# Row-max tiles of attention as one even stream, 14 places ahead, through two PSUM banks

### What does this kernel compute?

```python
# x: (2, 1024, 256); 16 heads of 16, 4 key/value heads
att = einsum('bhqd,bhkd->bhqk', q, k) * scale + alibi + causal
att = softmax(att)
y = einsum('bhqk,bhkd->bhqd', att, v) ... @ Wo
x = layernorm(x + y)
# router, top-1 expert: up * silu(gate), down; plus shared expert
x = layernorm(x + ffn(x))
```

### Which lines change?

The row-max tiles of units 1 to 7 become one stream. The turned maxima of unit u-1 take the third place in the stream of unit u, behind two tiles of unit u (`LEAD`). TensorE puts 14 places of the stream in front of the first scores (`AHEAD`) and keeps that distance, so that step u works through the rest of unit u+1 and the first 14 places of unit u+2. The nine groups of a step carry four or five places each (`LOTS`): one after the first half of the scores, two after the second half, in front of the weighted sum, and one or two behind it. The first group's scores of the next unit move to the last group of a step, ahead of its last weighted sum. Banks alternate by the place in the stream. The hardware loops of TensorE and VectorE over the units are unrolled. The order of accumulation in the weighted sums' banks is marked by position in place of by key block.

```diff
@@ -65,7 +65,15 @@
 
 def prob_group(s):
 
-    return [(j, 0, j, s) if s <= j else (j, 1, NQ - 1 - j, s - j - 1) for j in range(4)]
+    tiles = []
+    for j in range(4):
+        if s <= j:
+            tiles.append((j, 0, j, s, s == 0, s == j))
+        else:
+            qi, i, at = NQ - 1 - j, s - j - 1, NQ - 2 - 2 * j
+            kb = i if i < at else qi if i == at else i - 1
+            tiles.append((j, 1, qi, kb, i == 0, s == GROUPS - 1))
+    return tiles
 
 
 def first_tiles(n):
@@ -83,8 +91,26 @@
 A_TILES = row_max_tiles()
 NA = len(A_TILES) + 1
 GROUPS = 9
-LOT = (1, 2, 2)
-assert NA % 2 == 0 and GROUPS % STEP == 0
+LEAD, AHEAD = 2, 14
+LOTS = ((1, 2, 1), (1, 2, 2)) * 4 + ((1, 2, 1),)
+assert NA % 2 == 0 and GROUPS % STEP == 0 and sum(sum(lot) for lot in LOTS) == NA
+
+
+def max_index(u, t, last=False):
+
+    if t == NA - 1:
+        return u * NA + NA - 1 if last else (u + 1) * NA + LEAD - 1
+    if isinstance(u, int) and u == 0:
+        return t
+    return u * NA + (t - 1 if t < LEAD else t)
+
+
+def max_stream(u):
+
+    own = [(u, t) for t in range(NA - 1)]
+    if u == 0:
+        return own
+    return own[:LEAD] + [(u - 1, NA - 1)] + own[LEAD:] + ([(u, NA - 1)] if u == NU - 1 else [])
 
 
 def layer(nc, x_d, xT_d, wq_d, wk_d, wv_d, wo_d, rt_d, gu_d, dn_d, sg_d, su_d, sd_d, cf_d, cb_d, al_d, one_d, zero_d,
@@ -233,7 +259,9 @@
 
         def a_bank(u, t):
 
-            return t % 3 if isinstance(u, int) and u == 0 and t < NA - 1 else t % 2
+            if u == 0 and t < NA - 1:
+                return t % 3
+            return max_index(u, t, u == NU - 1) % 2
 
         block = ctx.enter_context(nc.Block())
 
@@ -272,9 +300,9 @@
                 sp.dma_start(yT_d[bank].rearrange("j d h t -> (j d) h t")[:, bass.ds(u * HG, HG), :],
                              yU[:, bank, :].rearrange("p (h t) -> p h t", h=HG)).then_inc(s_yst[bank], 16)
 
-            def max_rows(u, i):
-
-                sp.wait_ge(s_amax, u * NA + NA)
+            def max_rows(u, i, last=False):
+
+                sp.wait_ge(s_amax, max_index(u, NA - 1, last) + 1)
                 n = HG * NQ
                 for p in range(3):
                     sp.dma_start(Q6[i][p:p + 1, :, :].rearrange("o h t -> o (h t)")
@@ -311,7 +339,7 @@
                     load_unit(u + 2, (k + 2) % STEP)
                 store_y(u, 0)
                 if not last:
-                    max_rows(u + 1, (k + 1) % STEP)
+                    max_rows(u + 1, (k + 1) % STEP, isinstance(u, int) and u == NU - 2)
                 store_y(u, 1)
 
             def load_x(c):
@@ -436,11 +464,11 @@
             def max_tile(u, k, t):
 
                 bank = a_bank(u, t)
-                if isinstance(u, int) and u == 0:
+                if u == 0 and t < NA - 1:
                     if t >= 3:
                         pe.wait_ge(s_amax, t - 2)
                 else:
-                    pe.wait_ge(s_amax, u * NA + t - 1)
+                    pe.wait_ge(s_amax, max_index(u, t, u == NU - 1) - 1)
                 if t == NA - 1:
                     pe.wait_ge(s_mparts, u + 1)
                     pe.transpose(ps[0:3 * HG * NQ, bank, 0:P // 2].bitcast(BF16),
@@ -459,7 +487,7 @@
 
             def scores(u, k, s, hb):
 
-                for j, bank, qi, kb in prob_group(s)[2 * hb:2 * hb + 2]:
+                for j, _, qi, kb, _, _ in prob_group(s)[2 * hb:2 * hb + 2]:
                     if j % 2 == 0:
                         pe.wait_ge(s_exp, u * (2 * GROUPS) + 2 * s + j // 2 + 1)
                     o = ps[:, 4 + j, :]
@@ -475,43 +503,45 @@
                 pe.wait_ge(s_exp, u * (2 * GROUPS) + 2 * s + 4)
                 if s <= 1:
                     pe.wait_ge(s_yev, u * 2 + s + 1)
-                for j, bank, qi, kb in prob_group(s):
+                for j, bank, _, kb, begins, ends in prob_group(s):
                     mm = pe.matmul(ps[32 * j:32 * j + VP, 2 + bank, :], Vs[:, k, kb, :], probs[:, 4 * (s % 3) + j, :],
-                                   start=kb == 0, stop=kb == qi, skip_group_check=True)
+                                   start=begins, stop=ends, skip_group_check=True)
                 mm.then_inc(s_pv, 1)
 
-            def step(u, k, last=False):
-
-                todo = [] if last else list(range(NA))
-                if not last:
-                    pe.wait_ge(s_qk[(k + 1) % STEP], S_QK * NEXT(u, k))
-
-                def some(n):
-                    n = max(n, 0)
-                    for t in todo[:n]:
-                        max_tile(u + 1, (k + 1) % STEP, t)
-                    del todo[:n]
-
-                some(2)
+            def first_scores(u):
+
                 pe.wait_ge(s_mrow, u * 48 + 48)
                 pe.wait_ge(s_vs, u + 1)
-                for s in range(GROUPS):
-                    for hb in range(2):
-                        scores(u, k, s, hb)
-                        some(min(LOT[hb], len(todo) - 1) if s < GROUPS - 1 else hb)
-                    if s:
-                        weigh(u, k, s - 1)
-                    if s < GROUPS - 1:
-                        some(min(LOT[2], len(todo) - 1))
-                weigh(u, k, GROUPS - 1)
-
-            def NEXT(u, k):
-
-                if isinstance(u, int):
-                    return (u + 1) // STEP + 1
-                return IT[0] + (2 if k == STEP - 1 else 1)
-
-            IT = [None]
+                for hb in range(2):
+                    scores(u, u % STEP, 0, hb)
+
+            def some(todo, n):
+                for v, t in todo[:n]:
+                    if t == 0:
+                        pe.wait_ge(s_qk[v % STEP], S_QK * (v // STEP + 1))
+                    max_tile(v, v % STEP, t)
+                del todo[:n]
+
+            def step(u):
+                k = u % STEP
+                todo = max_stream(u + 1)[AHEAD:] if u + 1 < NU else []
+                if u + 2 < NU:
+                    todo += max_stream(u + 2)[:AHEAD]
+                for s in range(1, GROUPS + 1):
+                    a, b, c = LOTS[s - 1]
+                    if s < GROUPS:
+                        scores(u, k, s, 0)
+                        some(todo, a)
+                        scores(u, k, s, 1)
+                        some(todo, b)
+                    else:
+                        some(todo, a + b)
+                        if u + 1 < NU:
+                            first_scores(u + 1)
+                    weigh(u, k, s - 1)
+                    some(todo, c)
+                assert not todo
+
             for n in range(NJ):
                 if n == 1:
                     pe.wait_ge(s_w0, 16 * 4)
@@ -526,13 +556,10 @@
                         max_tile(0, 0, t)
             for t in first_tiles(NJ - 1):
                 max_tile(0, 0, t)
-            max_tile(0, 0, NA - 1)
-            with pe.Fori(0, LOOPS, 1) as it:
-                IT[0] = it
-                for k in range(STEP):
-                    step(it * STEP + k, k)
-            for u in range(LOOPS * STEP, NU):
-                step(u, u % STEP, last=u == NU - 1)
+            some(max_stream(1)[:AHEAD], AHEAD)
+            first_scores(0)
+            for u in range(NU):
+                step(u)
 
 
             def spread(c):
@@ -740,33 +767,39 @@
                 act.dma_start(xs_t[:, NT:MT, :], rows[:, 0:MT - NT, :]).then_inc(s_zf, 16)
                 act.dma_start(acc_d[NTOK:NTOK + NZ, :], rows[0:NZ, 0, 0:C]).then_inc(s_zf, 16)
 
-            def step(u, k):
-                for s in range(GROUPS):
-                    if isinstance(u, int) and u == NU - 2 and s < 5:
-                        load_gate_up(s)
-                    if isinstance(u, int) and u == NU - 1 and s < E - 5:
-                        load_gate_up(5 + s)
-                    if isinstance(u, int) and u == NU - 1 and s == E - 5:
+            def weights(u, s):
+                for hb in range(2):
+                    act.wait_ge(s_st, u * (2 * GROUPS) + 2 * s + hb + 1)
+                    if hb == 0:
+                        act.wait_ge(s_pv, u * GROUPS + s + 1)
+                    act.activation(probs[:, 4 * (s % 3) + 2 * hb:4 * (s % 3) + 2 * hb + 2, :],
+                                   ps[:, 4 + 2 * hb:6 + 2 * hb, :], ACT.Exp, scale=SCALE).then_inc(s_exp, 1)
+
+            def step(u, last=False):
+                for s in range(1, GROUPS):
+                    if isinstance(u, int) and u == NU - 2 and s <= 5:
+                        load_gate_up(s - 1)
+                    if last and s <= E - 5:
+                        load_gate_up(4 + s)
+                    if last and s == E - 4:
                         zero_slots()
-                    for hb in range(2):
-                        act.wait_ge(s_st, u * (2 * GROUPS) + 2 * s + hb + 1)
-                        if hb == 0:
-                            act.wait_ge(s_pv, u * GROUPS + s + 1)
-                        act.activation(probs[:, 4 * (s % 3) + 2 * hb:4 * (s % 3) + 2 * hb + 2, :],
```

(44 more changed lines are left out.)

### Where does the old version spend its time?

One profiled execution on the slowest core, in us unless ns is written; L12 is line 12 of the kernel. 1 busy time (PEld: TensorE's weight loads), 2 busy tenths in 40 slices (PEclk: granted clock), 3 DMA queues, 4 the chain that ended last, 5 costly groups with the idle time before them and its releaser, 6 DMA issues.

```text
span 606.5 us, 8230 instructions
## 1 busy us (share of the span) xinstructions
PE 544.5 (90%) x2579; PEld 262.8 (43%) x2602; DVE 305.8 (50%) x630; ACT 214.1 (35%) x311; POOL 124.3 (20%) x165
## 2 busy tenths in 40 slices
PE   5867699999999999999859799999999999999992
PEld 2332333333333333333212576466465666666652
DVE  1469586868768686868500753521221333333332
ACT  2320255555655555556556001201111223222220
POOL 4411000000000000000000110486001345455453
PEclk9977599999999999999988878999999999999997
DMA  7697300303040403127196280022112122222210
GB/s 228 155 253 213 71 24 26 63 19 85 19 86 17 82 21 72 31 76 293 26 361 156 91 286 1 2 69 105 35 52 87 44 70 69 62 79 56 76 45 35
DMA packets 41338, 55.24 MB, mean 91 GB/s; under 512 B 5705, under 2 KB 29645, under 8 KB 41270
## 3 DMA queue, kind: packets, MB, share of 16 engines
q1 hardware_dynamic: 29490, 31.33, 19.5%
q10 hardware_dynamic: 8840, 15.36, 8.0%
q0 software_dynamic: 2976, 8.14, 4.4%
HBM read 36.12 MB, written 18.51 MB: 90 GB/s over the span
## 4 chain that ended last, share of the span: by engine, by line
PE 71%; DVE 11%; DMA 5%; issue 3%; ACT 3%; SPq 2%; ACTq 2%; POOL 1%; POOLq 0%; DVEq 0%
PE ps L661 13%; PE ps L581 9%; PE ps L479 9%; DVE mx L823 9%; PE ps L455 9%; PE ps L468 7%; PE ps L680 7%; PE ps L592 5%; PE ps L553 2%; DMA qk_or_dn<-mrow 2%; PE ps L672 2%; PE ps L467 2%; SPq L280 2%; PE ps L423 1%; ACT probs L755 1%
## 5 line engine op out<-in xcount | busy, mean ns | idle before, releaser
L823 DVE TENSOR_REDUCE mx<-ps 128x1 f32<-128x512 f32 (+4 forms) x312 | 186.4, 645 | 57.2 <-PE ps L457 43.0
L755 ACT ACTIVATE probs<-ps 128x1024 f32<-128x1024 f32 x144 | 140.4, 1021 | 115.7 <-PE ps L468 108.7
L455 PE MATMUL ps<-qk_or_dn 103*128 103x512 bf16 (+3 forms) x384 | 115.8, 344 | 17.0 <-DMA qk_or_dn<-qparts 6.7
L468 PE MATMUL ps<-qk_or_dn 103*128 103x512 bf16 x288 | 93.3, 390 | 11.7 <-ACT probs L755 6.6
L455 PEld LDWEIGHTS ps<-qk_or_dn 103*128 103x128 bf16 x384 | 37.3, 99 | 124.3 <-DVE mx L823 99.8
L661 PE MATMUL ps<-wgu,tmp 128*128 x184 | 82.9, 593 | 0.1
L479 PE MATMUL ps<-probs,Vs 128*32 128x512 f32 x576 | 77.9, 613 | 1.3 <-ACT probs L755 1.2
L457 PE MATMUL ps<-cb 128*128 128x128 bf16 x256 | 52.7, 230 | 0.0
L1003 DVE TENSOR_TENSOR tmp<-tmp,ps 128x512 f32<-128x512 f32 x23 | 15.8, 688 | 64.6 <-PE ps L661 64.6
L661 PEld LDWEIGHTS ps<-wgu,tmp 128*128 128x128 f32 x184 | 33.2, 190 | 33.3 <-issue 33.3
L680 PE MATMUL ps<-qk_or_dn,tmp 128*128 x184 | 43.6, 380 | 0.8 <-ACT tmp L804 0.8
(11 more groups left out here) (108 smaller groups left out, 468.5 us busy)
## 6 DMA issues: line engine op xcount, KB each, us to landing
wgu<-in_gu ACTq DMA_DIRECT2D x8, 1024.0 KB, 6.6
qk_or_dn<-qparts SPq DMA_DIRECT2D x48, 128.0 KB
yT<-yU SPq DMA_DIRECT2D x16, 256.0 KB, 2.1
qk_or_dn<-in_dn SPq DMA_DIRECT2D x8, 512.0 KB, 7.9
qparts<-tmp SPq DMA_DIRECT2D x8, 384.0 KB, 2.7
tmp<-xs SPq DMA_DIRECT2D x23, 128.5 KB, 2.3
tmp<-yT SPq DMA_DIRECT2D x34, 64.0 KB
xs<-rows ACTq DMA_DIRECT2D x1, 2056.0 KB
```

What stands on the lines that cost most here:

```text
L455: mm = pe.matmul(o, q, K6[k][0:KROWS, k0:k0 + w], start=True, stop=not masked)
L468: mm = pe.matmul(o, K6[k][0:KROWS, kb * P:(kb + 1) * P], Q6[k][0:KROWS, :, qi * P:(qi + 1) * P], start=kb != qi, stop=True)
L755: act.activation(probs[:, 4 * (s % 3) + 2 * hb:4 * (s % 3) + 2 * hb + 2, :], ps[:, 4 + 2 * hb:6 + 2 * hb, :], ACT.Exp, scale=SCALE).then_i ...
L823: dve.tensor_reduce(o, ps[:, a_bank(u, t), 0:nh * w].rearrange("p (h w) -> p h w", h=nh), AX.X, ALU.max).then_inc(s_amax, 1)
```

### What were the times without the change?

| | |
|---|---|
| time, median of 3 runs | 612.38 us (608.93 to 613.71) |
| profiled execution | 608.35 us, span 606.5 us |
| TensorE matmul busy over the span | 544.5 us (90%) |
| VectorE busy over the span | 305.8 us (50%) |
| ScalarE busy over the span | 214.1 us (35%) |
| 160 to 190 us, in the attention | PE 28.23, DVE 22.20, ACT 17.14 us busy of 30 |
| chain that ended last | PE 71%, DVE 11%, DMA 5%, issue 3%, ACT 3% |
| reductions of row-max tiles (L823) | 312 times, 645 ns mean, 186.4 us |

### What happened to the run time?

Slower: a run takes 0.58% more time than it did.

| | before | after |
|---|---|---|
| time, median of 33 runs each | 611.12 us (608.12 to 614.56) | 614.54 us (612.65 to 617.35) |
| ratio | | 1.0058, 95% interval 1.0042 to 1.0073 |
| span of the profiled execution | 606.5 us | 614.9 us |
| one unit in steady state | 33.1 us | 33.2 us |
| from the first split of maxima to the last copy of attention | 268.7 us | 271.3 us |

The kernel became slower by 0.6%; the forecast was 3% faster. The two profiled executions differ by 8.4 us, more than the medians do. Of that, 2.0 us stand ahead of the first split and 1.7 us behind the router's logits, where the program is the same; both parts moved by as much between the other traces with this code, and are left out of what follows.

What follows compares the result with a forecast made beforehand. TensorE and VectorE were taken to hold the kernel in turn through two PSUM banks. Units gave 16 us, step 6 gave 6.4, the start cost 4.5: 18 us saved, to 594 us, range 585 to 604.

Steps and rivals of the forecast that it cites:

- units of 30.4 us: Steady attention units: VectorE busy 24.5 us plus 5.9 idle, 2.7 us less than 33.1, 16 us over the first six steps.
- a shorter last step with tiles: Step 6, only 27 of 40 places filled: about 26.7 us, 6.4 less, three groups running without tiles.
- a longer start: Ahead of the first scores: 14 tiles at 0.55 us on VectorE, first scores near 73 us, a loss of 4 to 5.
- The idle tail of VectorE: Unit's end, 131.19 to 136.17: VectorE only splits the maxima and waits; the change was to remove this.
- The gap of 0.65 us a group: At each of a unit's nine weighted sums: VectorE idles about 0.65 us, 5.9 us in all.
- The slower side: First step: TensorE's low clock persists, costing some 25 us, kernel 620 us; slower by over 1% given 0.04.

### Why was the prediction wrong?

The forecast was 594 us, 18 us less than before, from units of 30.4 us in place of 33.1 (16 us), a shorter last step with tiles (6.4 us) and a longer start (4.5 us). Measured: 0.6% slower, 614.5 against 611.1 us. In each unit TensorE makes nine weighted sums and works through 40 places of the stream; a place is a row-max tile, which VectorE reduces, or the turned (transposed) maxima of a unit, which VectorE copies.

**Main cause: a unit was forecast at 30.4 us and took 33.2, as long as before (33.1).** The forecast added VectorE's busy time, 24.5 us, and 5.9 us of idle time, 0.65 at each of nine weighted sums. Measured were 25.0 busy and 8.2 idle. The step that failed is this idle time: VectorE's idle tail at the end of a unit was counted as time of the path that would go, while the even order makes VectorE idle elsewhere for almost as long (8.5 us before). Two things stand behind that.

1. *The idle tail of VectorE was taken for lost time.* Before, VectorE reduced nothing for 5.0 us at each unit's end. But in that tail TensorE was at work, on four scores with their masks, two weighted sums and the next unit's first tiles, and this work moves with the order and does not go. With VectorE reducing only half of the columns, the old order kept its two intervals between weighted sums in the tail, 2.90 and 1.25 us, and its unit fell to 30.5 us in the groups with tiles; in the new order the unit fell to 30.5 us too. So VectorE's pace holds at least 2.6 or 2.7 us of a unit in either order, and it does so where there are tiles, not in the tail. The forecast of 30.4 us at full cost is as short as both orders become with half of the reductions' columns gone.

2. *The gap of 0.65 us a group was right for seven groups of nine, and wrong for two.* 30.4 us over nine groups is 3.38 us, and the seven ordinary intervals between weighted sums are 3.38 us on average (3.36, 3.39, 3.79, 3.15, 3.54, 3.48, 2.97). The other two are 4.80 and 4.74, 2.8 us above that together. Part of the 2.8 is not a fault of order: both hold five places of the stream, and the two ordinary intervals with five are 3.67 us on average, those with four 3.27. At these paces nine even groups would take 31.0 us (an estimate from the intervals), so 2.2 us are the excess of the two and 0.6 us would have been missed anyway.
   - In one of the two the split of the maxima stands in the stream: VectorE spends 1 us on it, and TensorE, which works in order, waits 0.59 us ahead of the turned maxima for the tiles behind the split and then 0.34 us for its bank. With three operations of the split left out, this interval fell from 4.80 to 4.25 us and the unit from 33.2 to 32.7. In the kernel before, the same cut left the unit at 33.1 us: there TensorE had other work meanwhile. The rest of the excess, about 0.6 us, was not tried.
   - In the other the last group puts five tiles in a row and then four scores and a weighted sum, so first TensorE waits at three tiles, up to 0.38 us each, and then VectorE idles 1.71 us. With these places spread between the scores as in the other groups, the interval fell from 4.74 to 3.75 us, the unit to 32.2 us and the kernel to 0.9974 of before (0.9943 to 1.0005). So the even stream is worth 0.9 us of a unit once this group is even too; both cuts together were not run.

   The diff shows both orders; they were read for what they removed, not followed place by place.

**The last step with tiles** was to give 6.4 us, with six groups at 3.4 us and three without tiles at 2.1, and gave 3.2 (32.9 to 29.7 us). The six took 20.7 us and two of the three 2.2 each; the third took 4.65. The last split has nothing behind it in the stream, so TensorE stands until it is done; the timeline of the changed kernel:

```profile
301.88 0.23 PE L474 MATMUL ps<-cb,mparts 128*96 128x128 bf16 x1 [1.97 <-DVE mparts L892]
```

**The start** was forecast at 4 to 5 us lost, and the first exponential came 4.1 us later. It can't be had back by a shorter front: with 3 places in front in place of 14 the first exponential came 3.7 us sooner, the first step took 4.0 us more, and the stretch to the end of attention was 271.5 against 271.3 us. Tiles cost as much in the step as in front; the 14 places in front are paid back only where they leave the end of the stream, by the 3.2 us just told. Start and end together are a loss of 0.9 us, where a gain of 2 was forecast.

**The slower side** that was named, the low clock holding through the first step at a price of 25 us, did not come. The clock granted to TensorE stayed at 0.50, which is 1.2 of 2.4 GHz, to about 83 us in place of 74, and the step to unit 1's first exponential took 35.2 in place of 34.6 us.

**Behind attention**, 47.0 us to the router's logits became 49.0. The forecast had nothing there. In three traces with the old order this stretch took 47.0 us, in five with the new order 48.7 to 50.7. In the new order the copy of unit 6's second bank waits behind the next unit's first exponentials; the reciprocals of the first batch then start 18.5 us before attention's last copy in place of 23.5, and TensorE meets a wait that the old trace lacks:

```profile
PE ps L570 <- DMA tmp<-rden: 1.0, 1, 1.0
```

That the later copy is what stretches this part is read from the traces and was not tried. Added up: 4.1 + 0.6 + 0.7 - 3.2 + 0.4 in attention and 2.0 behind it make 4.6 us; the medians differ by 3.4. The unrolled loops stand in every kernel with the new order and were not tried alone.

The share of busy time gave no warning. TensorE's was 28.2 of 30 us before and 28.0 after, with the waits for VectorE between matmuls grown from 1.1 to 4.7 us in 100. The Trainium skill, Perfetto Trace Analysis, Identifying the Most-Contended Engine, says that the share of time in matmuls doesn't tell how close TensorE is to its limit. The traces agree: at 28.2 of 30 us, half of the reductions' columns still took 2.6 us off a unit of 33.1. The same page of the Trainium skill, under Optimization Strategy, says that a gap which repeats on the engine that should be full can mean too few buffers in PSUM. Here the 1 us too much at the five tiles in a row repeated in each unit and went away with the same two banks, by their order; what half the reduction removed, 2.7 us a unit, would fit its sentence, but a third bank was not tried.

### What carries over to other kernels?

Idle time of the second engine is worth something only where the first one stands still beside it: look at what the first engine does in that time, and run once with the second engine's work halved. The run is the surer of the two: the waits listed between TensorE's matmuls were 1.1 us in 100 before, and half of the reductions' columns took off 2.6 us in 33. It shows how much the second engine's pace holds and in which groups, and is no floor for other orders. When a change spreads work evenly, write down what stands between two fixed points of the in-order engine, group by group, and look for the groups that differ (a run of tiles with nothing between them, a serial chain put into the stream), for here two groups of nine took back what the others gave. Work pulled ahead of a loop is paid at the front; count its return at the end separately.

### What did the runs show of the hardware?

Nothing about the engines themselves was unexpected. One number to keep: the intervals between weighted sums repeat to 0.02 us from steady unit to steady unit and from kernel to kernel where the order around them is the same (the one with the DMA of the maxima in the kernel before, to 0.03), so a change of one group is read from one trace, while whole times move by 1% from run to run.
